# Layer-one expert bias: from a TensorE product to a VectorE addition of an fp32 row

### What is the reference?

```python
def reference(x, adj, ...):
    x = x + gnn(layernorm(x), adj)            # quantized weights and activations, then adj @ support
    return x + ffn(layernorm(x))

def ffn(x):
    logits = x @ Wr + br
    topk_w, topk_idx = top_k(softmax(logits), 2)      # weights renormalised to sum 1
    h = einsum('nc,ech->neh', x, W1) + b1             # b1: [16, 512]
    h = layernorm(h) * g1 + be1
    h = gelu(h)
    expert_out = einsum('neh,eho->neo', h, W2) + b2
    return sum(take(expert_out, topk_idx) * topk_w)
```

### What does the change do?

The bias of layer one is no longer split and multiplied. It is loaded as an fp32 row, repeated on all 128 partitions, into a ring of four experts, on the same queue and ahead of the same weights as before; the product on TensorE is left out for layer one (layer two keeps its own). VectorE adds the row while it moves the layer-one result from PSUM to a new tile `h_sb` in SBUF; the statistics and `h_hat` then read `h_sb`. The scratch copy in DRAM of the split bias is kept for layer two alone.

```diff
             def load_layer(n, e, at, par, ring):
-                sp.dma_start(bias_row[n][0:2, ring].bitcast(F32), bias_dram[n, e]).then_inc(raw_in[n], 16)
+                if n:
+                    sp.dma_start(bias_row[0:2, ring].bitcast(F32), bias_dram[e]).then_inc(raw_in[n], 16)
+                else:
+                    row = e if not isinstance(e, int) else slice(e, e + 1)
+                    sp.dma_start(b1_rows[:, ring], b1[row, :].broadcast_to([P, D])).then_inc(raw_in[n], 16)
                 for h in range(2):
                     sp.dma_start(w_raw[:, n, par, h * HALF:(h + 1) * HALF],
...
-            def slot_stats(s, par):
+            def slot_stats(s, par, e):
                 dve.wait_ge(mm1, s + 1)
-                link(dve.bn_stats(h_stats[:, par, :], h_ps(par)))
+                link(dve.tensor_tensor(h_sb[:, par, :], h_ps(par), b1_rows[:, bass.ds((e & 3) * D, D)], ALU.add))
+                link(dve.bn_stats(h_stats[:, par, :], h_sb[:, par, :]))
                 dve.sem_inc(dve_turn, 1)
                 link(dve.bn_aggr(h_mv[:, par, :], h_stats[:, par, :]))
...
-                dve.tensor_scalar(h_hat[:, par, :], h_ps(par), h_mv[:, par, 0:1], h_rs[:, par, 0:1], ALU.subtract, ALU.mult
+                dve.tensor_scalar(h_hat[:, par, :], h_sb[:, par, :], h_mv[:, par, 0:1], h_rs[:, par, 0:1], ALU.subtract, ALU.mult
                                   ).then_inc(h_hat_ok, 1)
...
             def layer(dst, n, par, e, act_hi, act_lo, done):
 
-                pe.matmul(dst, two_rows[:, :], bias_row[n][:, bass.ds((e & 3) * D, D)], start=True, stop=False)
+                if n:
+                    pe.matmul(dst, two_rows[:, :], bias_row[:, bass.ds((e & 3) * D, D)], start=True, stop=False)
                 for c in range(C):
                     at = bass.ds((e & 1) * (C * D) + c * D, D)
-                    pe.matmul(dst, act_hi[:, par, c * P:(c + 1) * P], w_hi[:, n, at], start=False, stop=False)
+                    pe.matmul(dst, act_hi[:, par, c * P:(c + 1) * P], w_hi[:, n, at], start=not n and c == 0, stop=False)
```

More of the change, by code:

```diff
@@ L248, in gnn_moe_program @@
         end_gnn = where[0]
-        bias_row = [place(f"bias_row{n}", [P, 4 * D], F32R) for n in (1, 2)]
+        b1_rows = place("b1_rows", [P, 4 * D], F32)
+        bias_row = place("bias_row", [P, 4 * D], F32R)
         where[0] = end_fixed
@@ L261, in gnn_moe_program @@
         xt_lo = place("xt_lo", [P, 2, D], F32R)
+        h_sb = place("h_sb", [P, 2, D], F32)
         h_hat = place("h_hat", [P, 2, D], F32)
@@ L468, in _ @@
             sp.wait_ge(bias_ok, 1)
[L469 to L473, removed]
+            for h, half in enumerate((bias_hi, bias_lo)):
+                sp.dma_start(bias_dram[:, h, :], half[0:E, :].bitcast(F32)).then_inc(bias_out, 16)
+            sp.wait_ge(bias_out, 32)
+            sp.wait_ge(bias_zero, 1)
             for n, e in ((0, 0), (1, 0), (0, 1), (1, 1)):
@@ L501, in _ @@
             own.link(pool.memset(b_raw[:, :], 0.0))
[L502 to L505, removed]
+            pool.dma_start(b_raw[0:E, :], b2).then_inc(bias_in, 16)
+            pool.memset(bias_row[:, :].bitcast(F32), 0.0).then_inc(bias_zero, 1)
             neg_half = const("neg_half")
@@ L980, in split_bias @@
             def split_bias():
-                dve.wait_ge(bias_in, 32)
+                dve.wait_ge(bias_in, 16)
                 link(dve.tensor_copy(bias_hi[:, :], b_raw[:, :]))
@@ L1193, in slot @@
                 split_next(1, expert_in(word, par), starts_in(word, par))
-                slot_stats(s + 2, par)
+                slot_stats(s + 2, par, expert_in(word, par + 2))
                 split_next(0, expert_in(word, par + 2), starts_in(word, par + 2))
@@ L1202, in _ @@
             live = dve.value_load(pairs[0:1, 0:1], min_val=1, max_val=SLOTS // 2)
-            slot_stats(0, 0)
+            slot_stats(0, 0, 0)
             split(1, 0, 1)
@@ L1206, in _ @@
             slot_x_lo(2, 0)
-            slot_stats(1, 1)
+            slot_stats(1, 1, expert_in(word, 1))
             split_next(0, expert_in(word, 1), starts_in(word, 1))
@@ L1212, in _ @@
                 with dve.If(j < live):
-                    own.enter(j - 1, 2 * 2)
+                    own.enter(j - 1, 2 * 3)
                     word = load_plan(dve, j)
@@ L1511 @@
     xn_rows = nc.dram_tensor("xn_rows", [N, ROW], F32, kind="Internal").ap()
-    bias_dram = nc.dram_tensor("bias_dram", [2, E, 2, D], F32, kind="Internal").ap()
+    bias_dram = nc.dram_tensor("bias_dram", [E, 2, D], F32, kind="Internal").ap()
     out = nc.dram_tensor("out", [_OUT_ROWS, D], F32, kind="ExternalOutput").ap()
```

### What did one profiled run look like?

How to read it: one execution, slowest core, us unless ns; L and a number is a source line. 1 busy time by engine, 2 the same in 40 slices (tenths; PEclk the granted TensorE clock), 3 DMA queues, 4 the chain that set the end, 5 groups by cost and what they waited for, 6 DMA issues and landing times.

```text
span 574.1 us, 10611 instructions
## 1 busy us (share of the span) xinstructions
PE 497.4 (87%) x2384; PEld 402.9 (70%) x2385; DVE 366.2 (64%) x729; ACT 286.1 (50%) x484; POOL 205.4 (36%) x238
## 2 busy tenths in 40 slices
PE   0079999899999995489899999997997999999992
PEld 0058888788877774476688788886876888778881
DVE  4979775745757478346765675676676756775440
ACT  0046545434343331433666676668567766665440
POOL 7200000321261718024344444444344344444442
PEclk9999999989999998558999999999998999999997
DMA  8502122644454534715876777767697686644443
GB/s 295 213 0 79 69 74 74 209 164 176 148 185 147 182 115 125 256 41 180 282 167 148 196 173 176 193 158 196 164 318 193 151 259 153 140 75 74 74 75 55
DMA packets 33031, 88.27 MB, mean 154 GB/s; under 512 B 6032, under 2 KB 6048, under 8 KB 32880
## 3 DMA queue, kind: packets, MB, share of 16 engines
q1 hardware_dynamic: 18752, 56.53, 30.1%
q0 software_dynamic: 9648, 23.09, 20.3%
q10 hardware_dynamic: 4608, 8.39, 3.9%
HBM read 68.60 MB, written 19.40 MB: 153 GB/s over the span
## 4 chain that ended last, share of the span: by engine, by line
PE 51%; DVE 18%; ACT 8%; issue 7%; DMA 5%; POOL 5%; DVEq 2%; ACTq 1%; SPq 1%; POOLq 0%
PE ps L1419 9%; PE ps L1417 9%; PE ps L1418 9%; PE ps L1255 5%; PE ps L1242 5%; DVE w_lo L1176 3%; PE ps L1414 3%; PE ps L1437 3%; ACT w_hi L772 2%; POOL rstd L526 2%; DMA w_raw<-in_w 2%; DMA x_sb<-in_x 2%; ACT adj_hi L642 2%; DVE adj_lo L909 2%; PE ps L1409 2%
## 5 line engine op out<-in xcount | busy, mean ns | idle before, releaser
L799 ACT ACTIVATE g_sb<-ps,be_sb,g_sb 128x128 f32<-128x128 f32 x160 | 60.3, 458 | 75.9 <-PE ps L1437 75.9
L1176 DVE TENSOR_TENSOR w_lo<-w_raw,w_hi x58 | 68.5, 1222 | 27.5 <-ACT w_hi L772 18.9
L569 POOL DMA_INDIRECT xg<-xn_rows,tok_i x45 | 47.8, 1063 | 104.0 <-ACT gate L778 73.2
L1272 PE MATMUL ps<-sup,adj_hi 128*128 128x512 f32 x192 | 79.1, 412 | 2.6 <-DVE adj_lo L909 2.5
L1272 PE MATMUL ps<-sup,adj_lo 128*128 128x512 f32 x192 | 75.9, 395 | 0.0
L602 POOL DMA_INDIRECT out<-y_sb,scat_i x39 | 64.3, 1649 | 17.1 <-issue 11.8
L1417 PE MATMUL ps<-w_hi,xt_hi 128*128 (+1 forms) x168 | 67.9, 404 | 0.0
L1419 PE MATMUL ps<-w_lo,xt_hi 128*128 (+1 forms) x168 | 67.8, 404 | 0.0
L1418 PE MATMUL ps<-w_hi,xt_lo 128*128 (+1 forms) x168 | 67.8, 403 | 0.0
L526 POOL TENSOR_SCALAR rstd<-mv 128x1 f32<-128x1 f32 x15 | 14.6, 973 | 146.8 <-DVE mv L973 146.8
L909 DVE SCALAR_TENSOR_TENSOR adj_lo<-adj_raw,small,adj_hi 128x1024 fp32r<-128x1024 f32 x32 | 40.7, 1272 | 39.9 <-ACT adj_hi L642 39.8
(11 more groups left out here) (168 smaller groups left out, 979.8 us busy)
## 6 DMA issues: line engine op xcount, KB each, us to landing
w_raw<-in_w SPq DMA_DIRECT2D x64, 512.0 KB
adj_raw<-in_adj_steps SPq DMA_DIRECT2D x32, 512.0 KB, 3.4
x_sb<-in_x SPq DMA_DIRECT2D x4, 1024.0 KB, 13.3
out<-x_sb ACTq DMA_DIRECT2D x16, 256.0 KB, 3.0
xn_rows<-xn ACTq DMA_DIRECT2D x16, 256.0 KB, 2.9
gw_raw<-in_gnn_w SPq DMA_DIRECT2D x1, 1024.0 KB, 5.0
xg<-xn_rows,tok_i POOLq DMA_INDIRECT x45, 4.1
out<-y_sb,scat_i POOLq DMA_INDIRECT x39, 5.0
```

Of the source, the lines that this page charges most:

```text
L569: return pool.indirect_dma_start(xg[:, s % 2, :], None, xn_rows, bass.IndirectOffsetOnAxis(ap=tok_i[:, s:s + 1], axis=0)).then_inc(gathere ...
L799: ins = act.activation(g_sb[:, par, c * P:(c + 1) * P], ht_ps(par)[:, c * P:(c + 1) * P], ACT.Gelu, scale=g1_sb[:, bass.ds(e_s * C + c, 1) ...
L1176: ins = dve.tensor_tensor(w_lo[:, n, at], w_raw[:, n, :, :].rearrange("p a n -> p (a n)")[:, at], w_hi[:, n, at].bitcast(F32), ALU.subtract)
L1272: ins = pe.matmul(acc_bank(t), part[:, n % 2, k * P:(k + 1) * P], sup[:, first_k + k, :], start=first_k + k == 0 and part is adj_hi, stop= ...
```

### What were the times without the change?

| | |
|---|---|
| median of 3 runs | 574.44 us (573.45 to 576.71) |
| profiled execution | 575.87 us, span 574.1 us |
| busy share of the span | PE 87%, PEld 70%, DVE 64%, ACT 50%, POOL 36% |
| first and last transposes of `h_hat` (L1437), x148, four a slot | 288.8 and 552.9 us |
| DMA busy share of 400 to 440, of 440 to 480, of 480 to 520 us | 0.81, 0.72, 0.54 |
| DVE busy in 400 to 440 us | 29.36 of 40 us |

### Did it help?

New time over old: 1.0126, so slower.

The changed kernel takes 583.1 us (580.8 to 583.89, 4 runs) against 575.58 us of the kernel before (573.45 to 577.35, 4 runs). The ratio is 1.0126, 95% interval 1.0077 to 1.0175: slower by 1.3%. TensorE has 42 products less, and the kernel is 7.5 us longer.

A forecast was written before the change was run, and what follows sets the result against it. The prediction took TensorE to set the pace in the expert half, with VectorE ahead only where both layers' weights are split. Its sum was 574.4 - 9.3 + 4 = 569.1 us; it predicted 569 us, range 563.5 to 575.5.

The forecast's parts named there:

- TensorE sets the pace in slots without a wait: Expert half: TensorE sets the pace, about 7 us a slot; the change takes one 0.23 us product from each.
- Nearly all of the 40 slots get it: Expert half: one 0.23 us product less in some 40 slots saves 9.3 us, nearly all on the path.
- The reading that TensorE is hardly idle: Expert half: h_hat transposes take 264.1 us for 36 to 39 slots, little more than TensorE's own 6.9 us each.
- VectorE's price: VectorE per slot: addition 685 ns, linked wait some 0.1 us, h_hat perhaps 0.3 us less; about 0.5 us more.
- Some 8 slots of weight changes: Slots splitting both layers' weights: VectorE works 8.2 us, so its 0.5 us shows; 4 us given back.
- The clock was put at nothing: TensorE's products: the sum has no term for a clock change; products are counted at a 0.23 us step.
- The row's load costs nothing: DMA: 256 KB per expert beside 2 MB of weights, DMA busy 0.54 to 0.81; nothing charged.
- The way to a slower kernel: VectorE paces most weight changes: about 15 slots lose 0.8 us each, 12 lost against 8 gained, 578 us; slower 0.16.

### Why was the prediction wrong?

The main cause of the measured outcome: the addition of 0.69 us on VectorE, made while an expert's weights are split, lengthens waits of TensorE that the product left out lengthens too, and behind the longer waits TensorE starts at half clock (products at a step of 0.43 us, not 0.23). With the addition alone left out, the row loads kept and the product still gone, the kernel took 571.29 us, 0.8% less than the kernel before; with it, 583.1 us. A slot is the work on one block of 128 gathered tokens; the traces hold 39 whole ones, numbered from 0. In them the two kernels differ by 11.8 us: 6.0 us are four slots that start at half clock only with the addition, 2.3 us are two slots in which TensorE waits for `w_lo` (the low part of split weights, `w_hi` being the high one; 1.2 us of longer waits, the rest the clock), and 3.8 us are nine slots that end in a wait for `h_hat`; the other slots even out. So some 7 us of the addition's 11.8 are the clock, and the rest is VectorE's work.

- **TensorE sets the pace in slots without a wait, and a product less is worth 0.23 us there.** Right: these went from 6.93 to 6.69 us.
- **Nearly all of the 40 slots get it, 9.3 us in all.** Wrong, and this term was mis-sized by half. Only 23 of 39 slots kept a gain, 5.2 us. In a slot in which the weights of both layers are split, the way to its end comes from layer two on TensorE in the slot ahead of it, through ScalarE's `w_hi` and VectorE's splits, and holds no product of layer one. One such slot and the one ahead of it (30 and 29) together took 15.10 us before, 15.10 us with the product and the addition both left out, and 15.40 us with the addition, whether the product was there or not. The product's removal alone brought 4.5 us from the first slot to the last. The reading that TensorE is hardly idle was too kind as well: 148 transposes are 37 slots, so 264.1 us are 36 steps of 7.3 us, not of about 7, against 6.93 us in a slot without a wait.
- **VectorE's price, 0.5 us a slot.** Right in its parts: the addition took 687 ns (685 expected), `h_hat` fell by 0.26 us (0.3 estimated), and in slot 30 VectorE's sequence of splits, statistics and `h_hat` grew by 0.30 us. The page "VectorE: DVE Perf Modes" of the Trainium skill (section "Why PSUM operands drop a tier") says why `h_hat` could gain: the faster mode needs both SBUF read ports, PSUM has one, and an fp32 operand in PSUM is held to the basic rate. The measured 805 to 544 ns agrees in direction.
- **Some 8 slots of weight changes give back 4 us.** The number was close and part of that was luck. Nine slots that end in a wait for `h_hat` gave back 5.1 us, but only five of them split both layers' weights, 2.7 us; the other four split one, where the prediction had the addition hidden, and gave 2.4 us. The two slots that wait for `w_lo` ahead of layer one were not counted, 2.4 us more. One of them ran six products at the lower clock that it had run at the upper one before.
- **The clock was put at nothing, without a reason.** This is the step that failed most. Behind a wait of 1.08 us (kernel before) products took 0.23 us; behind 1.86 us, in the same slot of the changed kernel, they took 0.43 us for some 4 us, which made the slot 8.43 us in place of 7.13. Keeping TensorE busy with products whose results are thrown away shortened that wait to 0.51 us, brought the products back to 0.23 us and the kernel from 583.1 to 577.21 us. Behind waits of 1.38 us (product put back beside the addition) and 1.55 us (addition left out) this slot stayed at full clock too. The Trainium skill, "TensorE: Matmul & The Clock Gate" (section "What's actually happening"), describes a gate with two rates, 1.2 and 2.4 GHz, of which the lower is the default and activity releases the upper. Its section "Wait — 56ns, not 53.3ns?" gives 426.7 ns for 512 columns at the lower clock; the 0.43 us here agrees with it, while the 0.23 us at the upper clock is above its 215.7 ns.
- **The row's load costs nothing.** Right: with the row loaded to one partition, 2 KB in place of 256 KB per expert, slots 3 to 39 took 269.67 us against 269.68.
- **The way to a slower kernel, 578 us: about 15 slots lose 12 us, the others gain 8.** The direction was right, and 15 slots did lose 12.4 us. That this met the 12 is luck, since each was to lose the 0.8 us of VectorE's work and nearly half of the loss was the clock; and the others gained 5.0 us, not 8. I gave it a chance of 0.16, too low: the chain of waits of the kernel before held VectorE for 18% of the span (graph half included), though TensorE was busy for 87%, and one slot of its expert half, behind a wait for `w_lo` of 2.95 us, already ran products at 0.43 us. That was there to be read.

Stays open: what exactly decides whether the clock falls. The length of the one wait is not the whole of it. Behind a wait of 1.95 us the slot numbered 2 ran at full clock with the addition left out and fell to half clock in the kernel with the thrown-away products. Before the change the same slot ran at full clock behind 1.82 us, hardly less than the 1.86 us that slowed a later slot of the changed kernel, and among the waits for `w_lo` one of 2.97 us was followed by full clock in the kernel before and one of 2.37 us by half clock in the kernel with the thrown-away products.

### What carries over to other kernels?

Work moved from the busiest engine to another is worth what it saves only in those stretches in which the busiest engine never waits for the other; sort the slots by what ends them before multiplying by their number. In the stretches that the other engine set here, both halves of the move lengthened TensorE's idle time, the saving as well as the added work: from 1.08 us to 1.55 by the saving alone, to 1.38 by the added work alone, to 1.86 by both. And look at the granted clock behind the longest waits of the kernel before: a wait that is just short enough is a cost that a small change can switch on, here 1.2 to 1.3 us for 0.8 us of waiting.

### What did the runs show of the hardware beyond that?

Adding useless work on TensorE made the changed kernel faster: twelve products of 256 columns ahead of each slot with two splits, and the time fell by 5.9 us, 1%. Putting back a product of 0.23 us in each slot, of zeros, cost nothing in total (582.67 against 583.1 us). In the traces three slots that had started at half clock kept the full one (3.8 us less), and the nine that end in a wait for `h_hat` became 1.7 us shorter; the product cost 4.9 us in the slots without a long wait, and the two that wait for `w_lo` grew by 1.1 us.

Reading SBUF in place of PSUM helped one operation and not the other: with fp32 rows of 512 columns the subtract and multiply that makes `h_hat` fell from 805 to 544 ns, while the statistics (`bn_stats`) took 694 ns from PSUM and 695 ns from SBUF.
